# The low part of the next tile's tokens, made in another place of VectorE's order

### What does this kernel compute?

```python
def _experts_mlp(x, g, W1, b1, W2, b2):          # C = 256, H = 1024
    xn = _rmsnorm(x, g)
    h = jnp.einsum('btc,ech->bteh', xn, W1) + b1
    h = jax.nn.gelu(h, approximate=False)
    return jnp.einsum('bteh,ehc->btec', h, W2) + b2
...
scores = jax.nn.sigmoid(u @ centroids)
gpk, i_topk = jax.lax.top_k(scores, K)           # K = 2 of 8
gk = gpk / scores.sum(axis=-1, keepdims=True)
routed_topk = jnp.take_along_axis(routed_all, i_topk[..., None], axis=2)
h_r = (gk[..., None] * routed_topk).sum(axis=-2)
return u + h_s + h_r
```

### What does the change do?

VectorE's subtraction for the next tile's tokens (`tokens_low`) moves from the end of chunk 6 (M - 2, with M = 8) to chunk 5 (XSTEP + 2), where it stands behind the subtraction of the Gelu pair of chunks 4 and 5 and ahead of weight pieces 5 and 6.

```diff
                         if n == 0 and m < NP1:
                             weights(0, 0, NP1 + m)
+                        if n < NT - 1 and m == XSTEP + 2:
+                            tokens_low(n + 1, 1 - i)
                         for piece in pieces_at(n, m):
                             weights(n + 1, 1 - i, piece)
                         if n < NT - 1:
                             if m == XSTEP:
                                 tokens(n + 1, 1 - i)
-                            if m == M - 2:
-                                tokens_low(n + 1, 1 - i)
                             if m == M - 1:
                                 owners(n + 1, 1 - i)
```

### What does the profiler show before the change?

One profiled execution on the slowest core, in us unless ns is written; L12 is line 12 of the kernel. 1 busy time (PEld: TensorE's weight loads), 2 busy tenths in 40 slices (PEclk: granted clock), 3 DMA queues, 4 the chain that ended last, 5 costly groups with the idle time before them and its releaser, 6 DMA issues. The chain is left out here.

```text
span 1424.5 us, 21891 instructions
## 1 busy us (share of the span) xinstructions
PE 1163.4 (82%) x7861; PEld 1006.7 (71%) x7861; DVE 1016.5 (71%) x2351; ACT 765.0 (54%) x1298; POOL 417.9 (29%) x397
## 2 busy tenths in 40 slices
PE   0264698797897897997987978589999999999996
PEld 0142476576676576775775867589999999999996
DVE  2356659669567667686595555399999999999893
ACT  2111245454444553554454443377777777777774
POOL 2412122141041031221320202044444554444443
PEclk9987799999999999999999999799999999999998
DMA  4799960000001010010000000477777787877782
GB/s 126 195 242 238 273 168 30 30 31 30 31 30 45 20 56 31 26 35 30 30 16 15 31 15 30 148 215 220 207 211 192 213 222 219 214 200 201 207 223 23
DMA packets 172560, 168.05 MB, mean 118 GB/s; under 512 B 48362, under 2 KB 159860, under 8 KB 172452
## 3 DMA queue, kind: packets, MB, share of 16 engines
q1 hardware_dynamic: 120884, 109.43, 24.7%
q10 hardware_dynamic: 37264, 38.54, 11.5%
q0 software_dynamic: 14304, 18.69, 7.9%
HBM read 109.42 MB, written 57.22 MB: 117 GB/s over the span
## 5 line engine op out<-in xcount | busy, mean ns | idle before, releaser
L1239 DVE TENSOR_TENSOR wlo<-raw,whi 128x512 fp32r<-128x512 f32 x312 | 234.6, 764 | 20.7 <-ACT whi L1189 14.6
L1159 PE MATMUL bank<-xhi,whi 128*128 128x256 f32 x624 | 179.3, 287 | 34.7 <-issue 26.7
L1211 ACT ACTIVATE hraw<-bank,b 128x256 f32<-128x256 f32 x312 | 148.6, 476 | 109.3 <-PE bank L1159 105.1
L973 PE MATMUL bank<-whs,shared_hhi 128*128 128x256 f32 x512 | 150.2, 293 | 49.4 <-DVE shared_hlo L727 49.4
L523 ACT ACTIVATE shared_hraw<-bank,b1s 128x512 f32<-128x512 f32 x128 | 88.1, 688 | 178.8 <-PE bank L988 172.4
L1281 DVE TENSOR_TENSOR hlo<-hraw,hhi 128x512 fp32r<-128x512 f32 x156 | 157.7, 1011 | 29.2 <-ACT hhi L1216 26.1
L1139 PE MATMUL bank<-whi,hhi 128*128 128x256 f32 x624 | 177.2, 284 | 0.0
L458 POOL DMA_INDIRECT sorted_tokens<-rowbuf,slots x64 | 66.7, 1042 | 373.3 <-DVEq L808 315.3
L1159 PE MATMUL bank<-xlo,whi 128*128 128x256 f32 x624 | 175.8, 282 | 0.0
L1159 PE MATMUL bank<-xhi,wlo 128*128 128x256 f32 x624 | 175.8, 282 | 0.0
L1139 PE MATMUL bank<-whi,hlo 128*128 128x256 f32 x624 | 173.3, 278 | 0.0
(11 more groups left out here) (248 smaller groups left out, 2759.1 us busy)
## 6 DMA issues: line engine op xcount, KB each, us to landing
raw<-in_L_ffn_W_r_dram SPq DMA_DIRECT2D x78, 1024.0 KB, 8.1
sorted_tokens<-base ACTq DMA_DIRECT2D x1, 33540.0 KB, 151.1
xt<-sorted_tokens SPq DMA_DIRECT2D x39, 260.0 KB, 2.8
big<-in_L_ffn_W_s_dram SPq DMA_DIRECT2D x4, 1024.0 KB
xb<-in_x_dram SPq DMA_DIRECT2D x8, 512.0 KB, 4.6
cb<-in_ctx_dram SPq DMA_DIRECT2D x8, 512.0 KB, 3.4
xr<-in_x_dram SPq DMA_DIRECT2D x8, 512.0 KB, 3.5
out_dram<-base ACTq DMA_DIRECT2D x8, 512.0 KB, 2.9
```

What stands on the lines that cost most here:

```text
L973: last = mm(down_bank[j // 2][:, (j % 2) * D:(j % 2 + 1) * D], h[:, k % NHB, j * P:(j + 1) * P], w[:, e, wsl], start=k == 0 and t == 0 and ...
L1159: last = nc.tensor.matmul(ub[:, 0:T], w[i][:, wsl], x_[i][:, k, :], start=k == 0 and t == 0, stop=k == KD - 1 and t == 2)
L1211: nc.scalar.activation(hraw[:, m % NHB, :], psum[m % NU][:, 0:T], ACT.Gelu, bias=b1[i][:, m:m + 1]).then_inc(t_gelu, 1)
L1239: nc.vector.tensor_tensor(wlo[i][:, psl], raw[i][:, psl], whi[i][:, psl].bitcast(fp32), ALU.subtract).then_inc(t_wlo, 1)
```

### How fast was the old version?

| | |
|---|---|
| time, median of 3 runs | 1425.78 us (1425.01 to 1428.15) |
| the profiled execution's own time, and its span | 1426.37 us, 1424.5 us |
| busy over the span | TensorE 1163.4, VectorE 1016.5, ScalarE 765.0, GpSimd 417.9 us |
| busy in one tile of the routed stage, 1197.57 to 1210.15 (12.58 us) | TensorE 11.86, VectorE 11.49, ScalarE 9.79, GpSimd 5.94 us |
| granted TensorE clock in that tile | 1.00 of full speed |
| first and last tile start with an "issue" piece in the chain | 945.21 and 1398.19 us, one each tile |

### Faster or slower?

The kernel now needs 2.4% less time.

The changed kernel takes 1392.45 us (median of 4 runs, 1389.1 to 1394.51) against 1426.32 us for the kernel before beside it (4 runs); the ratio is 0.9759, with a 95% interval of 0.9736 to 0.9783. The profiled execution took 1391.5 us, with a span of 1389.8 us.

The account below looks back on a forecast made before the run. The prediction took TensorE to set the routed stage's pace, with VectorE nearly as full. Removing the wait on the low part would gain 0.85 us on each of 37 tiles, 31 us, giving 1394 us, range 1388 to 1410.

Parts of the forecast that it names:

- 31 us for the stage: Routed stage: 0.85 us gained per tile on the 37 tiles whose start shows the wait, 31 us in all.
- That the input was there: Moved token subtraction on VectorE: its input is ready, as GpSimd's cast ends at 1206.73; subtraction can end near 1208.6.
- VectorE's floor: VectorE's tile in the routed stage: without its ScalarE waits about 11.76 us at least, falling 0.13 us behind per tile.
- the mean of 0.85: TensorE's tile starts in the routed stage: gain of 0.85 us per tile, on 37 tiles.
- The strongest way to the other side: TensorE without pauses gets a lower clock: at 0.9 a tile takes 12.92 us, 1438 us in all; slower overall 0.03.

### Why the forecast of 1394 us came out, and which step of it failed

**The cause.** TensorE set the pace of the routed stage. Before, it waited at 37 of the 39 tile starts until VectorE had written the next tile's low part (written at 1210.04 us, start at 1210.15): 0.72 us of pause, and 0.23 us more for the six matmuls behind it, which take 0.94 instead of 0.71 us, 0.95 us together. The change writes the low part 0.78 us ahead of the need, and the pause goes: a tile falls from 12.58 to 11.61 us, with TensorE busy all the time. This is shown from both sides. With the order of before and only that wait taken away (the low part written where no product reads it), a tile takes 11.62 us and the kernel 1398.93 us against 1426.39. With the changed order and a wait of about the same length put back at the tile's start (0.68 us, for the low part of weight piece 6), a tile takes 12.54 us and the kernel 1421.5 us.

**The sum.** 37 x 0.95 = 35.2 us, less 3.9 us at the last six tile starts, which still wait 0.19 to 0.48 us, and 1.1 us more at the second tile (first products 14.48 us apart before, 13.42 us after): 32.4 us, where the stage measures 32.8 us. The forecast had 31 us for the stage, and 1392.45 us lies in its range of 1388 to 1410 us.

**That the input was there.** The forecast took it that GpSimd's cast of the tokens, the input of the moved subtraction, ends well ahead of it, as it did before (at 1206.73 us). In the fast tiles that holds. In the six late ones it does not: the cast takes 1.54 us and the low part waits 0.51 us for it.

**The step that failed: VectorE's floor.** The forecast took VectorE's tile without its two waits, 12.58 - 0.82 = 11.76 us, as about the least that VectorE needs, saw it fall 0.13 us behind per tile, and so took 0.85 us per tile instead of 0.95. VectorE's floor is lower: the same 20 instructions take 9.76 us in a tile of the changed kernel. The 11.49 us of before held time in which a subtraction of VectorE lasted longer beside a GpSimd cast, as one of a Gelu pair that took 2.08 us and otherwise takes 0.69. The two rows of the kernel before, from VectorE's timeline and from GpSimd's:

```profile
1209.96 2.08 DVE L1281 TENSOR_TENSOR hlo<-hraw,hhi 128x512 fp32r<-128x512 f32 x1
...
1210.29 2.21 POOL L1304 CAST whi<-raw 128x512 fp32r<-128x512 f32 x2
```

In the changed kernel that subtraction is over at 1187.37, and the casts begin at 1187.51. A full busy row was read as work. The Trainium skill, Perfetto Trace Analysis, section Identifying the Most-Contended Engine, takes occupancy as a fair measure for the vector engine of how near it is to its limit; here the measurement differs, 11.49 against 9.76 us for the same list, and it decides.

**Why the mean of 0.85 still came out.** By another loss, one that the forecast did not have; that the two are of nearly one size, 37 x 0.10 = 3.7 us forecast and 3.9 us measured, is luck. VectorE and GpSimd form a ring through the tile: scaled tokens, GpSimd's token cast, two scatters (GpSimd's indirect writes of a tile's output), GpSimd's cast of weight piece 7, VectorE's subtraction for piece 7, and VectorE's list to the next scaled tokens. When one scatter of the changed kernel starts 0.37 us late and runs 0.23 us longer, VectorE comes to the scaled tokens late, and no longer waits for ScalarE behind them (0.34 us in a fast tile); its subtractions then follow each other closely, and GpSimd's cast waits for them: 1.54 instead of 0.96 us, and 2.00 instead of 1.83 us for the scatter behind it. Together these are 0.58 + 0.17 = 0.75 us, and the ring takes 12.35 instead of 11.61 us, longer than TensorE's tile. It does not return by itself: 1.45 us of extra GpSimd work in one tile left all 29 later starts late (1404.87 us). With GpSimd's cast of piece 7 moved ahead of the scatters, so that the scatters are out of the ring, no start is late (1384.75 us, the stage 468.7 us against 472.8 us). Why that one scatter came late is open, and nothing was tried on it. It belongs to the 32nd tile, and a scatter of the same tile starts late before (at 1320.88 us), without the wait (1290.70) and with the wait put back (1316.20), all with the same GpSimd list; before, the tile behind it still took 12.57 us. Where GpSimd's list was another, with piece 7 ahead or with the extra work, no scatter starts late there.

**The strongest way to the other side** that the forecast named was a lower granted clock for a TensorE without pauses, and 1438 us. The clock stayed at 1.00 in a tile with 11.61 of 11.61 us busy, as in the one with 11.86 of 12.58.

### What carries over to other kernels?

When the engine that sets the pace shows one short pause of "issue" per tile, look which instruction of another engine ends just ahead of its restart; moving that one instruction ahead of work that has a whole tile of time was worth the pause and the restart behind it here, 0.72 and 0.23 us, once per tile. A helper engine that is busy 91% of the time is not at its floor if its instructions take longer than their usual length: count instructions at that length instead (here 9.76 us, not 11.49). And a kernel whose helper engines wait on each other in a ring can have two rhythms, here 11.61 and 12.35 us, so look at the last tiles as well as at a middle one.

### What did the runs show of the hardware that was not expected?

GpSimd's token cast took 0.62 us in the kernel before, where VectorE stood idle as it started (1206.11). It took 0.96 us in a fast tile of the changed kernel, 1.54 us when two subtractions of VectorE followed each other ahead of the low part, and 2.75 us when four did (the order of before, without TensorE's wait on the low part), and in all three it ended 0.47 us after the end of the last of them (1183.07 + 0.69 = 1183.76 and 1183.27 + 0.96 = 1184.23; 1301.22 and 1301.69; 1303.68 and 1304.15). It did not end between two of them. In the third case the cast ran from 1301.40 to 1304.15, beside these rows of VectorE's timeline:

```profile
1301.19 0.69 DVE L1239 TENSOR_TENSOR wlo<-raw,whi 128x512 fp32r<-128x512 f32 x1
1301.78 0.69 DVE L1281 TENSOR_TENSOR hlo<-hraw,hhi 128x512 fp32r<-128x512 f32 x1
1302.39 1.29 DVE L1239 TENSOR_TENSOR wlo<-raw,whi 128x512 fp32r<-128x512 f32 x2
1304.19 0.69 DVE L1253 TENSOR_TENSOR xlo<-xT,xhi 128x512 fp32r<-128x512 f32 x1 [0.51 <-POOL xhi L1311]
```

The Trainium skill, SBUF — State Buffer, section Who interferes with whom, states that a vector instruction with two inputs in SBUF contends with a GpSimd instruction that reads SBUF, and that issue order decides who is blocked. The traces agree on the first: a subtraction took 2.08 us instead of 0.69 beside GpSimd's casts, and a cast 2.75 us instead of 0.62 beside the subtractions. On the second the starts in the rows differ, and they decide here: the subtraction of 2.08 us starts at 1209.96 and the casts beside it at 1210.29, and the cast that starts at 1301.40 also waited for the three subtractions that start behind it, at 1301.78 and 1302.39. So from the starts alone a reader cannot tell which of the two waits.
